# A GNN and FP4 feed-forward layer: order of the bf16 products in the segment sums, and the quantiser's block scales in PSUM

### What does this kernel compute?

```python
# graph part: x is layer-normed, RMS-scaled and projected to 256 columns first
xl, xr = (x @ Wl).reshape(n, 4, 64), (x @ Wr).reshape(n, 4, 64)
msg = xl[src] + xr[dst]
e = einsum('ehd,hd->eh', where(msg > 0, msg, 0.2 * msg), att)
p = exp(e - segment_max(e, dst)[dst])
alpha = p / (segment_sum(p, dst)[dst] + 1e-16)
x = x + segment_sum(alpha[..., None] * xl[src], dst).reshape(n, 256) @ W_up

# feed-forward part, on layer-normed x; fp4 works on blocks of 16 along the last axis
def fp4(x):
    scale = max(max(abs(block)) / 6, 1e-12)
    return GRID[searchsorted(MID, abs(block / scale))] * sign(block) * scale
h = silu(fp4(x) @ fp4(w_gate).T) * (fp4(x) @ fp4(w_up).T)
x = x + fp4(h) @ fp4(w_down).T
```

### What does the change do?

In the loops of the sums the products of two pairs are put in this order: rows of the first, rows of the second, small products of the first, small products of the second. The scale of a block and its inverse, which VectorE computes while it quantises the weights, stand in bank 5 of PSUM; they were in SBUF. Bank 5 so falls out of the rotation of the right-hand projection `right_rows`, which has three banks; it had four. The quantiser of the activations (`quantise`) keeps its scales in SBUF.

```diff
--- before.py
+++ after.py
@@ -41,7 +41,7 @@
 SLOTS = 3
 LINED = 160
 RANGES = ((0, 4), (4, 24), (24, PAIRS))
-XR_BANKS = (4, 5, 2, 3)
+XR_BANKS = (4, 2, 3)
 UP_BANKS = ((5, 0), (6, 1), (5, 0), (3, 0)) + ((4, 4),) * (NB - 4)
 DOWN_BANKS = (0, 3)
 SPLIT = 112
@@ -215,6 +215,7 @@
         node_ext = sb("node_ext", [BN, NB, EXT])
         psum = ctx.enter_context(nc.psum_tensor("psum", [P, 8, 512], fp32))
         bank = [psum[:, n, :] for n in range(8)]
+        wq_scale, wq_inverse = bank[5][:, 0:NQ], bank[5][:, NQ:2 * NQ]
 
         sum_at = psum[:, 0:5, :].rearrange("p a b -> p (a b)")
 
@@ -572,7 +573,7 @@
             upper_part(DOWN, 0)
             def xr_out(b):
                 act.wait_ge(xr_made, b + 1)
-                nc.scalar.activation(xr_sb[:, b, :], bank[XR_BANKS[b % 4]][0:BN, 0:HID], ACT.Copy,
+                nc.scalar.activation(xr_sb[:, b, :], bank[XR_BANKS[b % 3]][0:BN, 0:HID], ACT.Copy,
                                      scale=r_y[:, b:b + 1]).then_inc(xr_ready, 1)
 
             def onehots_out(number, g):
@@ -894,14 +895,14 @@
 
             def block_scales(kind, n):
                 dve.wait_ge(wq_in, 16 * order[kind](n) + 16)
-                most, scale = block_numbers(kind, q_max), block_numbers(kind, q_scale)
+                most, scale = block_numbers(kind, q_max), block_numbers(kind, wq_scale)
                 link(nc.vector.tensor_reduce(most, in_blocks(kind, q_in), AX.X, ALU.max, apply_absolute_value=True))
                 link(nc.vector.tensor_scalar(scale, most, 1.0 / 6.0, 1e-12, ALU.mult, ALU.max))
-                mark(nc.vector.reciprocal(most, scale))
+                mark(nc.vector.reciprocal(block_numbers(kind, wq_inverse), scale))
 
             def divide(kind, n):
                 settle()
-                nc.vector.tensor_tensor(in_blocks(kind, q_v), in_blocks(kind, q_in), per_element(kind, q_max),
+                nc.vector.tensor_tensor(in_blocks(kind, q_v), in_blocks(kind, q_in), per_element(kind, wq_inverse),
                                         ALU.mult).then_inc(q_exact_in, 1)
 
             def rounding_numbers(kind, n):
@@ -924,7 +925,7 @@
                     dve.wait_ge(wq_turned, 2 * order[kind](n))
                 near, _ = two_halves(q_m[0:rows_in[kind], :], width_of[kind])
                 nc.vector.tensor_tensor(in_blocks(kind, q_out), near.bitcast(bf16).rearrange("p (g e) -> p g e", e=FP4),
-                                        per_element(kind, q_scale),
+                                        per_element(kind, wq_scale),
                                         ALU.mult).then_inc(wq_ready, 1)
 
             dve.wait_ge(seg_copied, 1)
@@ -1386,12 +1387,12 @@
             pe.wait_ge(wr_in, 16)
 
             def right_rows(b):
-                if b >= 4:
-                    pe.wait_ge(xr_ready, b - 3)
-                elif b >= 2:
-                    pe.wait_ge(xl_ready, NB - 3 + b)
+                if b >= 3:
+                    pe.wait_ge(xr_ready, b - 2)
+                elif b >= 1:
+                    pe.wait_ge(xl_ready, NB - 2 + b)
                 for half in range(2):
-                    last = mm(bank[XR_BANKS[b % 4]][0:BN, 0:HID], hT[:, half, b * BN:(b + 1) * BN], wr_sb[:, half, :],
+                    last = mm(bank[XR_BANKS[b % 3]][0:BN, 0:HID], hT[:, half, b * BN:(b + 1) * BN], wr_sb[:, half, :],
                               start=(half == 0), stop=(half == 1))
                 last.then_inc(xr_made, 1)
 
@@ -1563,9 +1564,11 @@
                 pe.wait_ge(parts_ready, n + 1)
                 with pe.Fori(0, (last - first) // 4) as i:
                     columns = columns_of(8 * i + 2 * first, 8)
-                    for u in range(4):
-                        sum_rows(i, first + u, u, columns[2 * u:2 * u + 2])
-                        sum_parts(i, first + u, u, columns[2 * u:2 * u + 2])
+                    for two in ((0, 1), (2, 3)):
+                        for u in two:
+                            sum_rows(i, first + u, u, columns[2 * u:2 * u + 2])
+                        for u in two:
+                            sum_parts(i, first + u, u, columns[2 * u:2 * u + 2])
             first = PAIRS - PAIRS % 4
             columns = columns_of(2 * first, 2 * (PAIRS % 4))
             for u in range(PAIRS % 4):
```

### Where does the old version spend its time?

How to read it: one execution, slowest core, us unless ns; L and a number is a source line. 1 busy time by engine, 2 the same in 40 slices (tenths; PEclk the granted TensorE clock), 3 DMA queues, 4 the chain that set the end, 5 groups by cost and what they waited for, 6 DMA issues and landing times.

```text
span 631.9 us, 8365 instructions
## 1 busy us (share of the span) xinstructions
PE 548.6 (87%) x2261; PEld 383.0 (61%) x2262; DVE 494.0 (78%) x937; ACT 216.7 (34%) x468; POOL 178.1 (28%) x188
## 2 busy tenths in 40 slices
PE   2999979798888888885699999668979999999996
PEld 1888857576666656563488888425546555555552
DVE  5766679887797886556798887689988999999833
ACT  1022645454444433333265455023221232221210
POOL 0000577777777777771000000000000000000000
PEclk9999998998999999997599999896979999999999
DMA  9991454545464444341000099800001110011112
GB/s 287 264 235 54 127 154 129 180 140 162 135 182 138 132 119 113 102 110 35 1 0 1 6 252 175 314 0 2 0 0 33 32 33 29 4 33 33 33 32 65
DMA packets 33548, 61.28 MB, mean 97 GB/s; under 512 B 5103, under 2 KB 22124, under 8 KB 33522
## 3 DMA queue, kind: packets, MB, share of 16 engines
q1 hardware_dynamic: 25554, 38.85, 22.7%
q0 software_dynamic: 7968, 22.11, 13.1%
HBM read 50.20 MB, written 10.75 MB: 96 GB/s over the span
## 4 chain that ended last, share of the span: by engine, by line
PE 49%; POOL 22%; DVE 12%; issue 8%; DMA 8%; SPq 1%; ACT 1%; ACTq 0%; DVEq 0%
POOL arena L502 22%; PE psum L1541 13%; PE psum L1608 10%; PE psum L1628 8%; DMA arena<-xl_table,idx 7%; PE psum L1334 6%; PE psum L1588 5%; PE psum L1350 1%; PE psum L1597 1%; PE psum L1550 1%; DVE arena L876 1%; DVE arena L877 1%; DVE arena L868 1%; DVE arena L878 1%; DVE q_max L865 1%
## 5 line engine op out<-in xcount | busy, mean ns | idle before, releaser
L502 POOL DMA_INDIRECT arena<-xl_table,idx x166 | 168.0, 1012 | 63.1 <-issue 48.2
L1438 PE MATMUL psum<-arena,slide 128*128 (+1 forms) x332 | 104.6, 397 | 16.7 <-DMA arena<-xl_table,idx 15.5
L1433 PE MATMUL psum<-xr_all,onehotT 125*128 x332 | 103.6, 393 | 0.0
L1608 PE MATMUL psum<-arena 128*125 128x352 f32 x320 | 99.4, 470 | 1.8 <-ACT arena L713 1.8
L993 DVE SCALAR_TENSOR_TENSOR msg<-psum,att_row 128x512 f32<-128x512 f32 x83 | 56.7, 683 | 52.1 <-PE psum L1438 51.5
L1541 PE MATMUL psum<-arena,scratch 128*125 (+1 forms) x332 | 88.7, 406 | 1.1 <-DVE arena L1122 0.9
L1608 PEld LDWEIGHTS psum<-arena 128*125 128x125 f32 x320 | 61.4, 192 | 40.8 <-issue 7.6
L1438 PEld LDWEIGHTS psum<-arena,slide 128*128 128x128 f32 x332 | 60.5, 193 | 39.5 <-DMA arena<-xl_table,idx 17.4
L510 POOL TENSOR_TENSOR r_y<-r_a,r_half 125x1 f32<-125x1 f32 x10 | 5.8, 584 | 278.2 <-DVE r_a L1236 278.2
L580 ACT ACTIVATE scratch<-psum,part_no 125x256 f32<-125x256 f32 x83 | 39.1, 471 | 106.0 <-PE psum L1423 103.7
L1433 PEld LDWEIGHTS psum<-xr_all,onehotT 125*128 125x128 f32 x332 | 58.1, 194 | 10.5 <-issue 0.4
(11 more groups left out here) (225 smaller groups left out, 684.0 us busy)
## 6 DMA issues: line engine op xcount, KB each, us to landing
arena<-xT SPq DMA_DIRECT2D x5, 1000.0 KB, 12.1
arena<-x SPq DMA_DIRECT2D x5, 896.0 KB
arena<-x SPq DMA_DIRECT2D x1, 4480.0 KB
out<-arena SPq DMA_DIRECT2D x10, 448.0 KB
arena<-gu_table SPq DMA_DIRECT2D x1, 2816.0 KB, 38.4
arena<-xl_table,idx POOLq DMA_INDIRECT x166, 2.8
arena<-f_gu SPq DMA_DIRECT2D x5, 512.0 KB, 5.1
gu_table<-arena SPq DMA_DIRECT2D x5, 512.0 KB
```

Of the source, the lines that this page charges most:

```text
L502: nc.gpsimd.indirect_dma_start(out=gathered[:, s, :], out_offset=None, in_=xl_table[:, :], in_offset=bass.IndirectOffsetOnAxis(ap=idx[:, s ...
L1433: mm(messages_at(g)[:, u * HID:(u + 1) * HID], onehotT[:, g % SLOTS, u, :], xr_all[0:BN, bass.ds(columns[u], HID)], start=True, stop=False)
L1438: last = mm(messages_at(g)[:, u * HID:(u + 1) * HID], ident, row_at(arena[:, :], at if i is None else i * (2 * SPAN * ROW * WORD) + at, HI ...
L1608: last = mm(bank[5 + half][0:BN, 0:INTER], xqT[:, k, :], gu_sb[:, k, half * INTER:(half + 1) * INTER], start=(k == 0), stop=(k == KC - 1))
```

### How fast was the old version?

| what | value |
|---|---|
| time, median of 3 runs | 631.69 us (630.04 to 631.89) |
| the profiled execution's own time | 633.77 us |
| span of its profile | 631.9 us |
| TensorE busy | 548.6 us (87%) |
| VectorE busy | 494.0 us (78%) |
| GpSimd busy | 178.1 us (28%) |
| mean granted TensorE clock | 0.956 |
| chain that ended last, by engine | PE 49%, POOL 22%, DVE 12%, issue 8%, DMA 8% |

### What happened to the run time?

Faster: a run takes 1.1% less time than it did.

The changed kernel takes 623.8 us (median of 7 runs, 621.89 to 624.52); the kernel before took 630.6 us beside it (7 runs, 627.19 to 631.93). The ratio is 0.989, 95% interval 0.9862 to 0.9918.

What follows compares the result with a forecast made beforehand. The prediction took GpSimd's gathers to bound the scoring stage and TensorE the sums. It summed 631.7 - 6 - 1 = about 624.7 us, 8 in 10 between 620.0 and 629.5; faster 0.84, within 0.3% 0.11, slower 0.05.

Steps and rivals of the forecast that it cites:

- GpSimd bounds the scoring stage: Scoring stage: GpSimd issues gathers back to back, waiting for almost nothing else; time freed there comes off the path nearly whole.
- Of the 10.5 us by which the gathers are stretched, 6 to 7 us belong to the division and the scaling back: Scoring stage: stretching costs 166 x 0.063 = 10.5 us; nine tiles' divisions and scalings back, 0.3 to 0.9 us each, make 6 to 7.
- An operand in PSUM frees these instructions as it does the scoring instruction: Quantiser's division and scaling back: with an operand in PSUM, gathers beside them are not stretched; VectorE's durations hardly change.
- The evidence that the forecast gave for the scoring instruction: Scoring stage: a gather beside the scoring instruction, one operand in PSUM, still takes 0.95 us; beside the division 1.86 us.
- The new order of the products in the sums: Sums, bound by TensorE: halves changes between float32 and bf16, removes no product; 0 to 3 us over 79 pairs, 1 likely.
- A small product in eight in a row (0.075 us): Sums: eight small products in a row take 0.60 us, about 0.075 us each, hardly less than in the loop.
- The slots that come free in twos: Sums: slots come free about a pair later for the first, which VectorE's and ScalarE's lead should absorb.
- the way to a slower kernel: Sums: weighting late as slots free in twos, 0.3 us per pair, some 24 us, time about 648 us; slower 0.05.
- The lost bank of the right-hand projection: Right-hand projection, ahead of the scores: may cost TensorE a microsecond, where it can catch up with the gathers.
- Its two terms, 6 and 1 us: Scoring stage: 6 us from gathers freed beside division and scaling back; sums: 1 us from the new order of products.

### Why was the prediction right?

The main cause of the measured gain, 630.6 to 623.8 us, is the place of the quantiser's block scales. In the scoring stage GpSimd issues 166 gathers back to back, and the chain of waits runs through them. With the scales in SBUF a gather that started while VectorE's division or scaling back ran took up to 1.86 us instead of 0.95 us; with the scales in PSUM such a gather takes 0.95 us, and the stretch from the first to the last gather falls from 219.7 to 212.6 us in the two traces. With the scales moved alone, the sums left in their old order, the kernel took 623.87 us beside 629.14 us for before (ratio 0.9888, 0.9835 to 0.9942): most or all of the gain. With the new order alone it took 628.99 us (ratio 0.9989, 0.9956 to 1.0021).

Point by point:

- **GpSimd bounds the scoring stage, and what the gathers lose in length comes off the time.** Right. After the change the chain still has 23% on GpSimd, the gathers still wait for little else, and 22.5 us pass from the last gather to the sums, as the 22.7 us before. One kernel does not show it in its time: with only the scale in PSUM the gathers' stretch was about 2 to 4 us shorter than with both in SBUF, and the median only 0.7 us lower (628.9 us beside 629.6 us), within the spread.
- **Of the 10.5 us by which the gathers are stretched, 6 to 7 us belong to the division and the scaling back.** Right for the trace that it was read from: 3.5 and 3.1 us before, none after. The size owes something to luck. That execution took 633.77 us, longer than every timed run of the kernel (633.3 us at most); in a second trace with both scales in SBUF, that of the new order alone, the two instructions cost 1.0 and 3.2 us. How many gathers start inside such an instruction differs between executions. With only the inverse in PSUM the share of the division went and that of the scaling back stayed (2.8 us); with only the scale there it was the other way round (3.2 us beside the division).
- **An operand in PSUM frees these instructions as it does the scoring instruction, and they do not become slower.** Right: the division takes 1206 ns in the median after and 1210 ns before. The Trainium skill, "SBUF — State Buffer", section "Who interferes with whom", says that a VectorE instruction with two SBUF inputs contends with a GpSimd instruction that reads SBUF, and that one with at most one SBUF input outside the two-port modes does not; the trace agrees, with 1.86 us for a gather beside the one kind and 0.95 us beside the other. The evidence that the forecast gave for the scoring instruction was no test, though: the gather shown beside it starts 0.43 us ahead of it (216.22 and 216.65 us), and gathers that start ahead are not held up even by two SBUF operands. The same trace has a row that does test it, a gather that starts 0.06 us into a scoring instruction and takes its 0.95 us:

```profile
212.75 0.62 DVE L993 SCALAR_TENSOR_TENSOR msg<-psum,att_row 128x512 f32<-128x512 f32 x1
212.81 0.95 POOL L502 DMA_INDIRECT arena<-xl_table,idx  x1 [0.30 <-issue]
```

- **The new order of the products in the sums gives 0 to 3 us, 1 us likely.** Not contradicted: in the second loop of the sums a pair takes 1.048 us where it took 1.066 us, about 1 us over its 56 pairs, but the time of the kernel with the order alone is within the spread. Two figures of this step were off. A small product in eight in a row (0.075 us) was called hardly shorter than in the loop, where the row has 0.24 us for two, 0.12 us each; four together take 0.36 us, 0.09 us each. So a pair's small products went from 0.24 to 0.18 us, and only a third of that came off the pair's cycle. And the new order reaches the 76 pairs of the loops, not 79.
- **The slots that come free in twos are absorbed.** Right; the way to a slower kernel, weighting that comes late by 0.3 us a pair, did not appear. TensorE's matmuls are busy for 29.55 of 30 us from 310 to 340 us after the change, and a pair takes less time.
- **The lost bank of the right-hand projection may cost TensorE a microsecond.** It was not tried alone; no cost reached the time, as the kernel with the scales moved alone has the three banks too and takes 623.87 us.

The forecast of 624.7 us was 0.9 us above the measured median. Its two terms, 6 and 1 us, add to 7 us, against 6.8 us measured; it started from 631.7 us, the median of three runs, where seven gave 630.6 us. That the sum came so close is in part luck, as the spread of the size of the gathers' term shows.

### What carries over to other kernels?

Where GpSimd issues indirect gathers on the path that sets the end, look for gathers that are longer than their median and at the VectorE instruction that runs as they start. If it reads two SBUF operands, moving the small one to PSUM can free the gather at no cost to VectorE; here two such moves took 6.6 us of stretching out of the gathers, by the traces of before and after. Most of what is left to take in the changed kernel, 4.2 us, stands beside the bf16 rounding steps and the scores of the self loops, which have two SBUF operands as well, and beside the integer masks, which have one operand and a constant; whether the same move would free the gathers beside those was not tried.

### What did the runs show of the hardware?

The holding up depends on the moment at which the gather starts, not on how long the two run side by side. Gathers that started 0.08 and 0.09 us ahead of a division with two SBUF operands took their 0.95 us beside it. Gathers that started inside one ended 0.81 to 0.83 us after its end: 0.83 us at a division of the kernel before (213.88 + 1.21 = 215.09; its gather 214.06 + 1.86 = 215.92), 0.83 us at a scaling back and 0.82 us at a division of the two kernels with one scale in PSUM.

The eight traces together bear this out. All 121 gathers that started more than 0.025 us into a VectorE instruction with two SBUF operands, and more than 0.15 us before its end, were held up, and each ended 0.81 to 0.83 us after it. None of the 39 that started up to 0.12 us ahead of one was, nor any of the 101 that started 0.12 to 0.9 us ahead of one while nothing of this kind ran. None of the 323 that started in the same way inside an instruction with an operand in PSUM was held up either: 64 inside the quantiser's, 259 inside the scoring instruction.

That fits a gather that for a moment near its start needs something that such an instruction holds while it runs, and then has some 0.8 us of its own to do; it is a reading of these rows, not something that was measured by itself.

From this it follows that one such instruction of up to 1.2 us holds up at most one gather, as gathers start 1.25 us apart. That is why making the division twice from SBUF left the time at 629.78 us beside 629.14 us, where 4 to 8 us more had been expected: a gather held up by the first division moved the next one close to the end of the second, and in 10 of 18 cases a gather started just ahead of a division and went free.

Not only the float32 instructions do this, and not only those with two SBUF operands. In the changed kernel the timeline shows a gather beside a bf16 rounding step, which has two SBUF operands as well:

```profile
200.03 0.51 DVE L918 TENSOR_TENSOR arena<-arena 128x704 bf16<-128x704 bf16 x1
200.06 1.30 POOL L503 DMA_INDIRECT arena<-xl_table,idx  x1 [0.30 <-issue]
```

The step ends at 200.54 us and the gather at 201.36 us, 0.82 us later, as in the cases above. The integer masks of the quantiser, which read one SBUF operand and a constant, hold gathers up as well: in the eight traces all 36 gathers that started more than 0.025 us into one of them, and more than 0.15 us before its end, were lengthened, and ended 0.81 to 0.92 us after it. So two SBUF operands are enough to hold a gather up, but they are not the only case.
